# The scan's loads move one step ahead, 20 expert tiles run inside the scan, and all gathers move into the gating stage

## The chip, the core and the metric

One Trainium2 chip, one of its cores. The metric is the device time of one execution in microseconds (us); of the kernel before, three runs have a median of 1688.37 us (1687.68 to 1689.65).

## What is computed

Two gated layers on 8 sequences of 512 tokens with 128 features, in fp32. Layer 0, which the change touches, cut to what matters:

```python
xn = layernorm(x)
# branch 1: delta rule over 16 chunks of 32 tokens, state S carried from chunk to chunk
att = (I + strictly_lower(beta * k @ k.T)) ** -1          # per chunk
u, w = att @ v, att @ kb                                  # kb = beta * k
for n in range(16):
    u_adj = u[n] - w[n] @ S
    o[n]  = q[n] @ S + lower(q[n] @ k[n].T) @ u_adj
    S     = S + k[n].T @ u_adj
o = mix of (fir_short(v), fir_long(v), o, v) by a softmax gate; rmsnorm; @ W_o
# branch 2: each token goes to its 2 best of 8 experts
out = sum_e combine[:, e] * (gelu(xn @ w1[e] + b1[e]) @ w2[e] + b2[e]) + shared expert
x = x + branch1 * silu(branch2)
```

Layer 1 (attention, product keys) follows and is not touched.

## The kernel before

Each engine runs one program that is written out by hand, in order; engines wait for each other on semaphores. SP (SyncE) and POOL (GpSimd) issue the DMAs.

**Expert tiles.** The routed tokens are sorted by expert into 39 tiles (`NTL`) of 256 rows in `xs_d`. A tile takes three parts on TensorE: `rows_turn` (L1146, transposes the rows), `tile_hidden` (L1154, eight matmuls at L1162) and `tile_out` (L1166, L1172 and L1174). ScalarE answers each: a copy, four Gelus, a copy. SP's `tile_next(j)` (L859) then waits until tile j is through, loads the weights (four DMAs) and the rows of tile j+4 and stores tile j to `ys_d`. The first `NTB` = 23 tiles run as a batch ahead of the scan, the other 16 inside it. From tile `ONE_SLOT` = `NTB` - 4 on, the hidden layer has one buffer instead of two, because the keys of the scan take the other one.

**The scan**, 16 steps, each for all 8 sequences at once. On TensorE a step has four blocks of 16 matmuls with 64 columns: `step_so(n)` (L1218, state and output), the two halves of `step_kv(n+1)` (L1200; keys at L1207, values at L1214) and `step_m(n+2)` (L1187, the chunk's inverse, at L1197). Between them stand four places for tile parts (`tile_part`, L1228, and on ScalarE L1456), numbered 4n to 4n+3 through the scan; part k is part k % 3 of tile `NTB` + k // 3. VectorE does `state_back(n)` (L1769: a transpose at L1772, a masked product at L1774), four of the 13 filter taps of the step (`add_taps`, L1785), `step_back(n+1)` (L1778, at L1781), and the other nine taps. `step_so(n+1)` needs `state_back(n)` and `step_back(n+1)`. GpSimd spreads the keys of a step into a block matrix (`keys_spread`, L990).

**What sets the order of the scan's loads.** SP goes through them in order, with two buffers of each kind. In turn i it issues the inverse of step i+2 (`inverse_in`, L907, four DMAs), its keys (`keys_in`, L899), the values of step i+1 (`values_in`, L902, four DMAs at L904), and then `tile_next` for the tiles that end in step i (`TAIL`, L284):

```python
for n in range(2, NCH + 1):
    if n < NCH:  # waits for step_m(n-2) and keys_spread(n-2)
        inverse_in(n, n % 2); keys_in(n, n % 2)
    if n >= 3:   # waits for step_kv(n-3)
        values_in(n - 1, (n - 1) % 2)
    for k in TAIL[n - 2]: tile_next(k)
```

TensorE takes the values of step i+1 in step i. `tile_next` waits for `tile_out`, so turn i starts when the last tile that ends in step i-1 is through.

**Gathers and mix.** When all tiles are stored, GpSimd gathers each token's two expert rows back (`gathers(n)`, L999: four indirect DMAs at L1006, 16 sets in all) and VectorE adds them to the shared expert with their weights (`mix(n)`, L1798: four operations at L1806). The buffer of sets 0 to 7 (`yg[0]`) lies where the expert weights and later the products of the gating stage lie; that of sets 8 to 15 lies where the scan's keys and queries lie. Sets 0 to 7 are gathered from step `LATE` = 13 on; VectorE mixes them from step 14 on and after the last tap, and waits until all eight are in before the gating stage begins (L1825). Sets 8 to 15 come in the first four turns of the gating stage.

**The gating stage** is a pipeline over the 8 sequences (`body` on each engine): gate logits, softmax (`gate_weights`), weighting of the four paths (`weigh`), sums on GpSimd (`fuse_sum`, L1021), the rms norm (reciprocal at L1877), projection, residual. ScalarE applies the silu to the mixed experts in two halves (`gate_half`, L1517), in `body(1)` and `body(5)`.

Of the kernel before, what the change touches and what calls it, by code (L numbers as in the profile page):

```python
# [34 lines left out]
NTB = 23  # L35
# [46 lines left out]
def gated_two_layer_kernel(nc, a, out):  # L82
# [13 lines left out]
    with ctx:  # L96
# [107 lines left out]
        def staggered(eng, lead, follow):  # L204

            lead(0, 0)
            with eng.Fori(0, (NB - 2) // 2) as pair:
# [40 lines left out]
        yg = [RW[:, 4 * SW:8 * SW].rearrange("p (s q k d) -> p s q k d", s=8, q=2, k=2),  # L248
              RK[:, 0:4 * SW].rearrange("p (s q k d) -> p s q k d", s=8, q=2, k=2)]
# [33 lines left out]
        LATE = 13  # L283
        TAIL = [[NTB + k // 3 for k in range(4 * n, 4 * n + 4) if k % 3 == 2 and NTB + k // 3 < NTL] for n in range(NCH)]  # L284

# [528 lines left out]
        def _(sp):  # L814
# [107 lines left out]
            for n in range(2, NCH + 1):  # L922
                if n < NCH:
                    sp.wait_ge(S("sc_m"), n - 1)
                    inverse_in(n, n % 2)
                    sp.wait_ge(S("sc_k"), n - 1)
                    keys_in(n, n % 2)
                if n >= 3:
                    sp.wait_ge(S("sc_kv"), n - 2)
                    values_in(n - 1, (n - 1) % 2)  # L930
                for k in TAIL[n - 2]:
                    tile_next(k)
# [8 lines left out]
        def _(pool):  # L941
# [57 lines left out]
            def gathers(n):  # L999
# [3 lines left out]
                for q in range(2):  # L1003
                    for k in range(2):
                        col_ = k * NT + 2 * n + q
                        pool.indirect_dma_start(yg[n // 8][:, n % 8, q, k, :], None, ys_d,  # L1006
                                                bass.IndirectOffsetOnAxis(ap=slot[:, col_:col_ + 1], axis=0)).then_inc(S(f"y_back{n % 4}"), 16)
            pool.wait_ge(S("ya_mm"), NB + 1)
            for n in range(NCH):
                keys_spread(n)  # L1010
                if n == LATE:
                    pool.wait_ge(S("ys_out0"), 16 * ((NTL + 1) // 2))
                    pool.wait_ge(S("ys_out1"), 16 * (NTL // 2))
                if LATE <= n < LATE + 4:
                    gathers(2 * (n - LATE))
                    gathers(2 * (n - LATE) + 1)
            for n in range(2 * (NCH - LATE), 8):
                gathers(n)
            pool.wait_ge(S("sc_o"), NCH + CREDIT)

            def fuse_sum(b, r):  # L1021
# [5 lines left out]
                pool.tensor_tensor(oT[:, r], mC[:, 0], mC[:, 2], ALU.add).then_inc(S("fz_add"), 1)  # L1027
            for b in range(NB):
                if b < 4:
                    gathers(8 + 2 * b)  # L1030
                    gathers(9 + 2 * b)
                fuse_sum(b, b % 2)
# [3 lines left out]
        def _(pe):  # L1036
# [163 lines left out]
            def step_kv(n, r):  # L1200
# [7 lines left out]
                mm.then_inc(S("sc_km"), 1)  # L1208
                pe.wait_ge(S(f"ld_vs{r}"), 64 * (n // 2 + 1))
# [18 lines left out]
            def tile_part(k):  # L1228

                j = NTB + k // 3  # L1230
                if j < NTL:
                    if k % 3 == 0:
                        rows_turn(j, pb[5])
                    elif k % 3 == 1:
                        tile_hidden(j, 0)
                    else:
# [4 lines left out]
            step_kv(0, 0)  # L1241
# [3 lines left out]
            for n in range(NCH):  # L1245
                r = n % 2
                step_so(n, r)
                tile_part(4 * n)
                if n + 1 < NCH:
                    step_kv(n + 1, 1 - r)  # L1250
                tile_part(4 * n + 1)
                if n + 2 < NCH:
                    step_m(n + 2, r)
                tile_part(4 * n + 2)
                tile_part(4 * n + 3)
# [59 lines left out]
        def _(act):  # L1315
# [140 lines left out]
            def tile_part(k):  # L1456
                j = NTB + k // 3
                if j < NTL:
                    if k % 3 == 0:
                        rows_back(j, pb[5])  # L1460
                    elif k % 3 == 1:
                        tile_hidden(j, 0)
                    else:
# [9 lines left out]
            for n in range(NCH):  # L1473
# [5 lines left out]
                tile_part(4 * n)  # L1479
                tile_part(4 * n + 1)  # L1480
                if n + 2 < NCH:
                    m_back(n + 2)
                tile_part(4 * n + 2)
                tile_part(4 * n + 3)
# [32 lines left out]
            def gate_half(k):  # L1517
                act.wait_ge(S("mixed"), (k + 1) * NT)
                half = acc[:, k * (NT // 2):(k + 1) * (NT // 2), :]
# [431 lines left out]
```

## Time and profile before

| | |
|---|---|
| median of 3 runs | 1688.37 us |
| the profiled execution | 1696.88 us, span of its trace 1695.1 us, mean granted TensorE clock 0.826 of full speed |
| TensorE matmuls, weight loads | 1317.4 us (78%), 1031.6 us (61%) busy |
| VectorE, ScalarE, GpSimd | 1199.8 us (71%), 796.4 us (47%), 833.1 us (49%) busy |
| batch of 23 tiles | 338 to 490 us of the span |
| scan with 16 tiles | 490 to 824 us |
| gating stage up to layer 1 | 854 to 1000 us |
| layer 1 | 1000 to 1695 us |

How to read it: durations below come from this one execution, which took 8.5 us (0.5%) more than the median. A row of a timeline gives the start in the span, the duration, the engine and line, what was done, how often, and in brackets how long the engine had been idle and who ended that. Matmul durations overlap a little, so the distance between two starts is what a block costs. The granted clock has two levels here, 0.5 (1.2 GHz) and 1.0 (2.4 GHz) of full speed; a number between them is a mean over both.

### The profile page before, as it was taken

The page shows a single profiled execution, that of the slowest core. Times are in us where ns is not written, and L with a number is a line of the kernel's source. Part 1 is how long each engine was busy: PE and PEld are TensorE (multiplying, and loading weights), DVE is VectorE, ACT ScalarE, POOL GpSimd, SP SyncE. Part 2 cuts the span into 40 slices and gives each one's busy share as a digit, 9 for nine tenths or more (in the row PEclk, how much of TensorE's full clock was granted, in tenths as well). Part 3 has the DMA queues.
Part 4 walks back from the last instruction along what each step waited for, and adds up shares of the span by engine and source line. Part 5 has one row for each costly group of instructions (what it writes and reads, how often), then busy time and mean ns, then how long its engine had stood idle before and what let it go on. Part 6 is the DMA issues. An engine that isn't in the chain of part 4 may idle for free.

```text
span 1695.1 us, 22588 instructions
## 1 busy us (share of the span) xinstructions
PE 1317.4 (78%) x6854; PEld 1031.6 (61%) x6854; DVE 1199.8 (71%) x2307; ACT 796.4 (47%) x1143; POOL 833.1 (49%) x548
## 2 busy tenths in 40 slices
PE   4967878679898887988867757887887877887773
PEld 2435545457787776878645445656666666666573
DVE  4555555599705666366869755558999999999996
ACT  3543354233321211111156525457777877877762
POOL 0074432259310111014565200019999999999995
PEclk9976677588976877567779869998999999999987
DMA  6012211454642232222111020000000000000001
GB/s 217 4 44 57 52 40 34 98 165 130 183 123 52 62 81 63 64 48 54 31 37 38 15 69 1 0 1 1 1 1 1 0 0 1 0 0 1 1 1 50
DMA packets 176443, 77.14 MB, mean 46 GB/s; under 512 B 111420, under 2 KB 166628, under 8 KB 175972
## 3 DMA queue, kind: packets, MB, share of 16 engines
q1 hardware_dynamic: 170104, 62.91, 14.7%
q0 software_dynamic: 4496, 10.76, 2.1%
q10 hardware_dynamic: 1760, 2.49, 0.4%
q8 instruction: 37, 0.61, 0.2%
q14 instruction: 46, 0.38, 0.1%
HBM read 49.06 MB, written 27.07 MB: 45 GB/s over the span
## 4 chain that ended last, share of the span: by engine, by line
PE 42%; DVE 21%; issue 10%; ACT 10%; SPq 6%; POOL 5%; DMA 4%; DVEq 1%; ACTq 1%; POOLq 0%
DVE RW L799 7%; PE bank L1174 5%; PE bank L559 4%; ACT bank L667 4%; PE bank L1162 4%; PE bank L1105 3%; PE bank L546 3%; PE bank L1214 3%; DVE RP L771 3%; PE bank L1197 2%; POOL xs_d L953 2%; DVE RP L768 2%; DVE RF L1795 2%; PE bank L1172 2%; DMA RH<-xs_d 2%
## 5 line engine op out<-in xcount | busy, mean ns | idle before, releaser
L440 POOL TENSOR_TENSOR RW<-RW 128x1024 f32<-128x1024 f32 x256 | 495.2, 1971 | 179.0 <-ACT RW L649 147.8
L799 DVE SCALAR_TENSOR_TENSOR RW<-RW,RP,bank 128x1024 f32<-128x1024 f32 x256 | 313.3, 1277 | 22.1 <-ACT bank L667 21.5
L667 ACT ACTIVATE bank<-RW 128x1024 f32<-128x1024 f32 x256 | 260.3, 1026 | 63.3 <-DVE RW L799 54.5
L559 PEld LDWEIGHTS bank<-con,RW 128*128 128x128 f32 x2048 | 240.5, 147 | 70.7 <-DVE RW L799 36.4
L559 PE MATMUL bank<-con,RW 128*128 128x128 f32 x2048 | 268.1, 284 | 19.6 <-DVE RW L799 14.0
L994 POOL TENSOR_TENSOR RW<-RH,con 128x1024 f32<-128x1024 f32 x16 | 37.9, 2369 | 282.9 <-DMA RH<-klv_d 261.4
L1795 DVE SCALAR_TENSOR_TENSOR RF<-RV,small,RF 128x512 f32<-128x512 f32 x208 | 171.6, 825 | 6.3
L546 PE MATMUL bank<-RK 128*128 128x128 f32 x512 | 89.7, 347 | 89.1 <-DVE RK L787 89.1
L546 PEld LDWEIGHTS bank<-RK 128*128 128x128 f32 x512 | 82.7, 253 | 113.1 <-issue 84.6
L953 POOL DMA_INDIRECT xs_d<-RW,slot x64 | 65.3, 1020 | 98.7 <-DVE slot L1711 82.3
L1437 ACT ACTIVATE RH<-bank,eb 128x256 f32<-128x256 f32 x156 | 64.2, 470 | 96.1 <-PE bank L1162 81.7
L1174 PE MATMUL bank<-RW,RH 128*128 128x128 f32 x624 | 103.7, 317 | 0.0
L961 POOL TENSOR_TENSOR RP<-RK,con 128x512 f32<-128x512 f32 x32 | 40.7, 1280 | 127.9 <-PE bank L1087 67.2
L1162 PE MATMUL bank<-RH,RW 128*128 128x256 f32 x312 | 97.9, 470 | 2.3 <-issue 2.3
L1174 PEld LDWEIGHTS bank<-RW,RH 128*128 128x128 f32 x624 | 87.2, 216 | 10.8 <-issue 2.9
L1772 DVE STREAM_TRANSPOSE RS<-bank 128x256 f32<-128x256 f32 x15 | 6.7, 450 | 123.0 <-PE bank L1223 123.0
L1214 PE MATMUL bank<-RS,RW 128*128 128x64 f32 x256 | 52.7, 392 | 44.0 <-DMA RW<-klv_d 44.0
L1162 PEld LDWEIGHTS bank<-RH,RW 128*128 128x128 f32 x312 | 71.3, 240 | 15.1 <-issue 3.8
L1444 ACT ACTIVATE RH<-bank 128x256 f32<-128x256 f32 x39 | 15.0, 385 | 139.0 <-PE bank L1174 139.0
L1214 PEld LDWEIGHTS bank<-RS,RW 128*128 128x128 f32 x256 | 50.5, 302 | 45.2 <-DMA RW<-klv_d 45.2
L1087 PE MATMUL bank<-RK,RP 128*128 (+1 forms) x256 | 44.1, 338 | 37.5 <-POOL RP L961 37.4
L1087 PEld LDWEIGHTS bank<-RK,RP 128*128 128x128 f32 x256 | 41.8, 249 | 44.1 <-issue 43.1
(260 smaller groups left out, 2640.7 us busy)
## 6 DMA issues: line engine op xcount, KB each, us to landing
RW<-in_w SPq DMA_DIRECT2D x78, 256.0 KB
xs_d<-RS SPq DMA_DIRECT2D x1, 4992.0 KB, 17.0
RH<-xs_d SPq DMA_DIRECT2D x39, 128.0 KB, 2.4
ys_d<-RH SPq DMA_DIRECT2D x39, 128.0 KB, 2.4
klv_d<-RA SPq DMA_DIRECT2D x8, 512.0 KB, 5.3
RH<-klv_d SPq DMA_DIRECT2D x16, 256.0 KB, 3.5
RA<-in_x SPq DMA_DIRECT2D x4, 512.0 KB, 6.1
gram_d<-RA SPq DMA_DIRECT2D x8, 256.0 KB, 3.3
```

The source lines that it names most:

```text
L440: pool.tensor_tensor(Z[:, h].rearrange("p (i j) -> p i j", i=NK), sim[:, q % 2, h, 0, :].unsqueeze(2).to_broadcast([P, NK, NK]), sim[:, q ...
L546: mm = pe.matmul(pb[0][:, 0:D], Wt[:, q % 2, e, :], up[:, e, :], start=(e == 0), stop=(e == EB - 1))
L559: mm = pe.matmul(pb[2 + e // 4][:, (e % 4) * P:(e % 4 + 1) * P], Z[:, h, e * P:(e + 1) * P], ident, start=(h == 0 and e % 4 == 0), stop=(h ...
L667: act.activation(SG[:, h % RING, :], Z[:, h, :], ACT.Sigmoid).then_inc(S("sg_done"), 1)
L799: dve.scalar_tensor_tensor(Z[:, h, :], Z[:, h, :], t8[:, q % 2, h, 7:8], SG[:, h % RING, :], ALU.is_ge, ALU.mult).then_inc(S("mk_done"), 1)
L953: pool.indirect_dma_start(xs_d, bass.IndirectOffsetOnAxis(ap=slot[:, k * NT + t:k * NT + t + 1], axis=0), xn[:, t, :], None).then_inc(S("s ...
L1087: mm = pe.matmul(bank[:, i, 0:2 * C], KX[:, q % 2, i, :], kq[:, bass.ds(b * NCH + (q * 4 + i), 1), :, :].rearrange("p n s c -> p (n s c)") ...
L1162: pe.matmul(pb[b0 + m // 2][:, (m % 2) * TT:(m % 2 + 1) * TT], ew1[:, j % EWN, m * P:(m + 1) * P], xgT[:, j % 2, :], start=True, stop=True ...
L1174: mm = pe.matmul(y, hE[:, h_slot(j), m, q * P:(q + 1) * P], ew2[:, j % EWN, m, :], start=False, stop=(m == MB - 1))
L1214: mm = pe.matmul(so_ps[r][:, b, :], Vb[:, r, b, :], Mb[:, b, :], start=(b == 0), stop=False, skip_group_check=True)
L1437: act.activation(hE[:, h_slot(j), m, :], pb[b0 + m // 2][:, (m % 2) * TT:(m % 2 + 1) * TT], ACT.Gelu, bias=eb1[:, j % EWN, m:m + 1]).then_ ...
L1795: dve.scalar_tensor_tensor(dst, vT[:, b, k:k + L], col("fl", k), dst, ALU.mult, ALU.add).then_inc(S("fir"), 1)
```

## The change

`NTB` goes from 23 to 19 (and `ONE_SLOT` with it from 19 to 15), so 20 tiles stand in the scan, and the places for their parts are used up to the last of step 14. SP issues the inverse and the keys of a step one turn earlier and the values of a step one turn earlier, against the tiles' turns. `step_kv` is cut into `step_k` and `step_v`; a tile part stands between the two, and ScalarE's order follows. `LATE` goes: no gather stands in the scan. All 16 sets land in one buffer over the scan's keys and queries (`RK`), eight DMAs ahead of each `fuse_sum`; `mix` runs four sets at a time at the end of VectorE's `body(1)`, `body(3)`, `body(5)` and `body(7)`, and ScalarE applies the silu in four quarters (`gate_pair`) at the end of its bodies of the same numbers. The wait for 32 mixes ahead of the gating stage goes.

```diff
-NTB = 23
+NTB = 19
...
-        yg = [RW[:, 4 * SW:8 * SW].rearrange("p (s q k d) -> p s q k d", s=8, q=2, k=2),
-              RK[:, 0:4 * SW].rearrange("p (s q k d) -> p s q k d", s=8, q=2, k=2)]
+        yg = RK[:, :].rearrange("p (n q k d) -> p n q k d", n=NCH, q=2, k=2)
...
-        LATE = 13
-        TAIL = [[NTB + k // 3 for k in range(4 * n, 4 * n + 4) if k % 3 == 2 and NTB + k // 3 < NTL] for n in range(NCH)]
+        PARTS = [[divmod(k, 3) for k in range(4 * n, 4 * n + 4)] for n in range(NCH)]
+        TAIL = [[NTB + x[0] for x in PARTS[n] if x and x[1] == 2 and NTB + x[0] < NTL] for n in range(NCH)]
...
             sp.wait_ge(S("inv_out"), 16)
-            for n in range(2, NCH + 1):
-                if n < NCH:
-                    sp.wait_ge(S("sc_m"), n - 1)
-                    inverse_in(n, n % 2)
-                    sp.wait_ge(S("sc_k"), n - 1)
-                    keys_in(n, n % 2)
-                if n >= 3:
-                    sp.wait_ge(S("sc_kv"), n - 2)
-                    values_in(n - 1, (n - 1) % 2)
-                for k in TAIL[n - 2]:
-                    tile_next(k)
+
+            def keyed_in(n):
+                sp.wait_ge(S("sc_m"), n - 1)
+                inverse_in(n, n % 2)
+                sp.wait_ge(S("sc_k"), n - 1)
+                keys_in(n, n % 2)
+            keyed_in(2)
+            for n in range(NCH):
+                if n + 3 < NCH:
+                    keyed_in(n + 3)
+                if n + 2 < NCH:
+                    sp.wait_ge(S("sc_kv"), n + 1)
+                    values_in(n + 2, n % 2)
+                for j in TAIL[n]:
+                    tile_next(j)
...
             for n in range(NCH):
                 keys_spread(n)
-                if n == LATE:
-                    pool.wait_ge(S("ys_out0"), 16 * ((NTL + 1) // 2))
-                    pool.wait_ge(S("ys_out1"), 16 * (NTL // 2))
-                if LATE <= n < LATE + 4:
-                    gathers(2 * (n - LATE))
-                    gathers(2 * (n - LATE) + 1)
-            for n in range(2 * (NCH - LATE), 8):
-                gathers(n)
+            pool.wait_ge(S("ys_out0"), 16 * ((NTL + 1) // 2))
+            pool.wait_ge(S("ys_out1"), 16 * (NTL // 2))
             pool.wait_ge(S("sc_o"), NCH + CREDIT)
...
+            gathers(0)
+            gathers(1)
             for b in range(NB):
-                if b < 4:
-                    gathers(8 + 2 * b)
-                    gathers(9 + 2 * b)
+                if b + 1 < NB:
+                    gathers(2 * b + 2)
+                    gathers(2 * b + 3)
                 fuse_sum(b, b % 2)
...
             for n in range(NCH):
                 r = n % 2
                 step_so(n, r)
-                tile_part(4 * n)
+                tile_part(n, 0)
                 if n + 1 < NCH:
-                    step_kv(n + 1, 1 - r)
-                tile_part(4 * n + 1)
+                    step_k(n + 1, 1 - r)
+                tile_part(n, 1)
+                if n + 1 < NCH:
+                    step_v(n + 1, 1 - r)
+                tile_part(n, 2)
                 if n + 2 < NCH:
                     step_m(n + 2, r)
-                tile_part(4 * n + 2)
-                tile_part(4 * n + 3)
+                tile_part(n, 3)
...
-                tile_part(4 * n)
-                tile_part(4 * n + 1)
+                tile_part(n, 0)
+                tile_part(n, 1)
+                tile_part(n, 2)
                 if n + 2 < NCH:
                     m_back(n + 2)
-                tile_part(4 * n + 2)
-                tile_part(4 * n + 3)
+                tile_part(n, 3)
...
-            def gate_half(k):
-                act.wait_ge(S("mixed"), (k + 1) * NT)
-                half = acc[:, k * (NT // 2):(k + 1) * (NT // 2), :]
-                act.activation(half, half, ACT.Silu).then_inc(S("g_ready"), 1)
+            def gate_pair(k):
+                act.wait_ge(S("mixed"), (k + 1) * 4 * TPB)
+                pair = acc[:, 2 * k * TPB:2 * (k + 1) * TPB, :]
+                act.activation(pair, pair, ACT.Silu).then_inc(S("g_ready"), 1)
...
-                if isinstance(b, int) and b == 1:
-                    gate_half(0)
-                if isinstance(b, int) and b == 5:
-                    gate_half(1)
+                if b % 2 == 1 and b < NB:
+                    gate_pair(b // 2)
...
-                if LATE < n <= LATE + 4:
-                    mix(2 * (n - LATE) - 2)
-                    mix(2 * (n - LATE) - 1)
-            for k in range(2 * (NCH - LATE) - 2, 8):
-                mix(k)
-            dve.wait_ge(S("mixed"), 32)
...
                 if out_on:
-                    dve.wait_ge(S("g_ready"), 1 if b < 6 else 2)
+                    dve.wait_ge(S("g_ready"), b // 2)
                     gated_residual(b - 2)
-                if 2 <= b < 6:
-                    mix(4 + 2 * b)
-                    mix(5 + 2 * b)
+                if b % 2 == 1 and b < NB:
+                    for n in range(2 * b - 2, 2 * b + 2):
+                        mix(n)
```

## Rows read from the trace of the kernel before

**Rows 1.** Two stretches by engine: the batch of tiles, the scan with its tiles.
```profile
core 0: us, PE busy (x) PEld busy (x) DVE busy (x) ACT busy (x) POOL busy (x), PEclk, DMA share, GB/s
338.00:490.00 152.00, 128.98 (x690) 104.34 (x691) 113.64 (x128) 54.37 (x139) 81.83 (x75) 0.89 0.57 161
...
504.00:824.00 320.00, 269.76 (x1443) 249.32 (x1442) 192.34 (x237) 52.40 (x127) 50.50 (x29) 0.69 0.25 57
```
**Rows 2.** Who waited for whom: microseconds in total, times, longest.
```profile
PE bank L1214 <- DMA RW<-klv_d: 44.0, 8, 7.4
```
**Rows 3.** Timeline of SP, then of TensorE, around one stall (start, duration, what).
```profile
570.30 0.36 SPq L849 DMA_DIRECT2D RW<-in_w  x1
...
575.85 2.62 SPq L904 DMA_DIRECT2D RW<-klv_d  x4
...
580.52 3.68 PE L1214 MATMUL bank<-RS,RW 128*128 128x64 f32 x16 [7.44 <-DMA RW<-klv_d]
```
**Rows 4.** Timeline of TensorE: one step and one tile at 2.4 GHz.
```profile
626.08 1.90 PE L1207 MATMUL bank<-RS,RW 128*128 128x64 f32 x16
...
629.82 1.90 PE L1197 MATMUL bank<-RH,RW 128*128 128x64 f32 x16
631.55 1.95 PE L1162 MATMUL bank<-RH,RW 128*128 128x256 f32 x8
634.43 0.48 PE L1172 MATMUL bank<-eb,con 1*128 1x128 f32 x2 [0.93 <-ACT RH L1437]
...
637.34 1.90 PE L1223 MATMUL bank<-RK,RP 128*128 128x64 f32 x16
```
**Rows 5.** Timeline of TensorE: the last weight block before and the first after a clock fall.
```profile
712.24 0.48 PE L1172 MATMUL bank<-eb,con 1*128 1x128 f32 x2 [0.93 <-ACT RH L1437]
...
715.84 3.52 PE L1223 MATMUL bank<-RK,RP 128*128 128x64 f32 x16
```
**Rows 6.** Timeline of TensorE: hidden layers of tile 18 and tile 22, end of the batch.
```profile
457.34 1.89 PE L1162 MATMUL bank<-RH,RW 128*128 128x256 f32 x8
...
477.74 1.89 PE L1162 MATMUL bank<-RH,RW 128*128 128x256 f32 x8
```
**Rows 7.** Timeline of VectorE: the scan's first two steps and its end.
```profile
507.99 0.45 DVE L1772 STREAM_TRANSPOSE RS<-bank 128x256 f32<-128x256 f32 x1 [9.58 <-PE bank L1223]
...
525.92 0.45 DVE L1772 STREAM_TRANSPOSE RS<-bank 128x256 f32<-128x256 f32 x1 [5.64 <-PE bank L1223]
...
799.97 0.45 DVE L1772 STREAM_TRANSPOSE RS<-bank 128x256 f32<-128x256 f32 x1 [4.93 <-PE bank L1223]
...
814.35 0.44 DVE L1772 STREAM_TRANSPOSE RS<-bank 128x256 f32<-128x256 f32 x1
...
826.55 2.18 DVE L1806 SCALAR_TENSOR_TENSOR acc<-RW,scal,acc 128x128 f32<-128x128 f32 x8
828.65 10.19 DVE L1795 SCALAR_TENSOR_TENSOR RF<-RV,small,RF 128x512 f32<-128x512 f32 x13
```
**Rows 8.** Timeline of GpSimd: one key spread, two gathers.
```profile
809.96 2.34 POOL L994 TENSOR_TENSOR RW<-RH,con 128x1024 f32<-128x1024 f32 x1
...
833.67 1.27 POOL L1006 DMA_INDIRECT RW<-ys_d,slot  x1 [0.30 <-issue]
...
841.55 2.32 POOL L1006 DMA_INDIRECT RW<-ys_d,slot  x1 [0.30 <-issue]
```
**Rows 9.** Timeline of VectorE and ScalarE in the gating stage.
```profile
854.18 0.22 DVE L1833 TENSOR_TENSOR RH<-bank,rows 128x64 f32<-128x64 f32 x1
...
923.21 3.35 DVE L1877 RECIPROCAL RW<-RW 128x512 f32<-128x512 f32 x1
...
946.62 3.35 DVE L1877 RECIPROCAL RW<-RW 128x512 f32<-128x512 f32 x1 [2.76 <-ACT RW L1515]
...
961.77 3.35 DVE L1877 RECIPROCAL RW<-RW 128x512 f32<-128x512 f32 x1 [1.58 <-ACT RW L1515]
...
938.48 1.91 ACT L1520 ACTIVATE acc<-acc 128x2048 f32<-128x2048 f32 x1 [9.95 <-DVE acc L1806]
```

More of the change, by code:

```diff
@@ L1005, in gathers @@
                         col_ = k * NT + 2 * n + q
-                        pool.indirect_dma_start(yg[n // 8][:, n % 8, q, k, :], None, ys_d,
+                        pool.indirect_dma_start(yg[:, n, q, k, :], None, ys_d,
                                                 bass.IndirectOffsetOnAxis(ap=slot[:, col_:col_ + 1], axis=0)).then_inc(S(f"y_back{n % 4}"), 16)
@@ L1198, in step_m, with step_k @@
                 mm.then_inc(S("sc_m"), 1)
-            def step_kv(n, r):
+            def step_k(n, r):
                 pe.wait_ge(S("sc_mb"), n + 1)
@@ L1208, in step_kv, with step_v @@
                 mm.then_inc(S("sc_km"), 1)
+            def step_v(n, r):
                 pe.wait_ge(S(f"ld_vs{r}"), 64 * (n // 2 + 1))
@@ L1226, in step_so, with tile_part @@
                 mm.then_inc(S("sc_o"), 1)
[L1228 to L1232, printed above, removed]
+            def tile_part(n, at):
+                if PARTS[n][at]:
+                    j, kind = NTB + PARTS[n][at][0], PARTS[n][at][1]
+                    if j < NTL and kind == 0:
                         rows_turn(j, pb[5])
-                    elif k % 3 == 1:
+                    elif j < NTL and kind == 1:
                         tile_hidden(j, 0)
-                    else:
+                    elif j < NTL:
                         tile_out(j, pb[7])
@@ L1240, in _ @@
             pe.wait_ge(S("xt_ready"), NTB)
-            step_kv(0, 0)
+            step_k(0, 0)
+            step_v(0, 0)
             step_m(1, 1)
@@ L1454, in _, with tile_part @@
             tile_back(NTB - 1, pb[4])
[L1456 to L1459, printed above, removed]
+            def tile_part(n, at):
+                if PARTS[n][at]:
+                    j, kind = NTB + PARTS[n][at][0], PARTS[n][at][1]
+                    if j < NTL and kind == 0:
                         rows_back(j, pb[5])
-                    elif k % 3 == 1:
+                    elif j < NTL and kind == 1:
                         tile_hidden(j, 0)
-                    else:
+                    elif j < NTL:
                         tile_back(j, pb[7])
@@ L1805, in mix @@
                             dve.wait_ge(S("mixed"), 4 * n + q + 1)
-                        dve.scalar_tensor_tensor(acc[:, t, :], yg[n // 8][:, n % 8, q, k, :], tw[:, k, t:t + 1], acc[:, t, :],
+                        dve.scalar_tensor_tensor(acc[:, t, :], yg[:, n, q, k, :], tw[:, k, t:t + 1], acc[:, t, :],
                                                  ALU.mult, ALU.add).then_inc(S("mixed"), 1)
```

## The prediction

> **What bounds the kernel now.** I read the stages first. In the scan VectorE is busy 192 of 320 us and TensorE 270, but at a granted clock of 0.69, so neither is at its limit [rows 1]. The list of waits names the gap: eight of the sixteen value blocks wait for their values, 44.0 us in all [rows 2]. The two queues side by side say why: SP starts on a finished tile's weights at 570.30, gets to the values at 575.85 and is through at 578.47; TensorE, which wants them in this very step, starts 2.05 us after that, having stood 7.44 us [rows 3]. SP is not overloaded (8.2 us of issues there, against steps of some 20 us), it is asked too late. Third, the clock: the same block of 16 matmuls takes 3.52 us at 1.2 GHz and 1.90 at 2.4 [rows 4, 5]; the first block after the stall took 3.68 [rows 3], so each stall is also paid in slow matmuls.
>
> **What a step costs without the stalls.** On TensorE at 2.4 GHz, start to start: the two halves of the key and value step with a row turn 3.74 us, the inverse block 1.73, a hidden layer 1.95 (2.88 less the wait of 0.93), a tile's output 2.91 [rows 4]. Taking the state block as long as the inverse block, a step with 4/3 tiles is 3.52 + 1.73 + 1.73 + 4/3 x (0.22 + 1.95 + 2.91) = 13.75 us. On VectorE a step is 12.20 us by itself (814.35 to 826.55) and 14.38 when a key spread of 2.34 us runs beside its taps (799.97 to 814.35) [rows 7, 8]. In a full step the spread follows the value block and always meets taps. So VectorE sets the pace, at 14.38; the bounds are 13.75 (no meeting: TensorE's own time) and 14.54 (the whole 2.34 us lost). The late issue can't come back: SP's work for a tile and a step's transfers is 8.2 us, so 4/3 of that at most in a step, 10.9, under 14.4, and the new order asks a full step ahead; the buffers that it overwrites were freed in the step before, so the added distance meets no new wait. ScalarE's order keeps each answer behind its question; between hidden layer and output a block now stands, and the 0.93 us wait goes.
>
> **The change, part by part**, against the profiled execution (span 1695.1 us, 1696.88 in all, 8.5 above the median).
> - *Four tiles fewer in the batch.* Tiles 18 to 22 start their hidden layers from 457.34 to 477.74, 5.1 us each [rows 6]: -20.4 us. The single hidden buffer moves with them; those four tiles already run with it.
> - *The scan.* From the first state transpose to the end of the last taps: 507.99 to 838.84, 330.9 us [rows 7]. After: the first step as it was, since its transfers come early and the clock is low either way (507.99 to 525.92, 17.9 us), 14 steps of 14.38 = 201.3, the last 13 taps 10.2; in all 229.4. That is -101.4 us, with 2.1 us of mixes in it that leave the scan. The four added tiles fill places on TensorE that are already counted in its 13.75.
> - *The head of the gating stage.* Between last tap and first logits stand 15.3 us of mixes and of waits for gathers [rows 7, 9]. The logits need neither: -15.3 us. The first 16 gathers take 16 x 1.57 = 25 us [rows 8] from the last state block on; VectorE has the last taps, the logits, the softmax and the first weighting to do meanwhile, about as long, and then only the first sum waits, a few us at most. The last tile ends in step 14 and is stored under step 15, so the gathers' wait for it is covered too.
> - *The gating stage.* Eight more sets of mixes, four operations of 0.27 us each: +8.7 us [rows 7]. A silu call behind fresh mixes stops VectorE, because the exponentials of the next softmax are queued behind it on ScalarE: the turn with it takes 23.41 us (923.21 to 946.62), the next, without mixes, 15.15; less 2.2 us of mixes that is 6.1 for the wait, with the silu itself 1.91 of it [rows 9]. Before, one of two calls is so exposed; after, four, each with half the silu: 3 x 6.1 - 4 x 0.95 = +14.5. In all +23.2. Bounds: nothing for the waits, +8.7, to +27.
> - *Eight gathers ahead of each sum on GpSimd*, 8 x 1.57 = 12.6 us, wait every second turn for the first two mixes, with a sum queued behind them; that sum is wanted a silu, a softmax, a norm and a weighting later, about as long. Counted at nothing; gathers at the slowest row, 2.62 us, are a rival.
> - *The clock.* One fall in the trace came with no stall for a transfer: after a wait of 0.93 us and a tile's output at 2.4 GHz the next block took 3.52 us [rows 5]; the same wait before 634.43 let 2.4 GHz stand [rows 4]. A step at 1.2 GHz costs 13.75 x 3.52/1.90 = 25.5, 11.1 more than 14.38. I take one such step, an estimate between none and four: +11.1.
>
> Sum: -20.4 - 101.4 - 15.3 + 23.2 + 11.1 = -102.8 us. Off the median: **1585.5 us**.
>
> **Rivals.**
> - *The clock falls again and again.* TensorE now waits some 0.6 us in each step for VectorE. If such short idle times are enough, as after 711.3, some five steps are slow: +44 on the forecast, **1630**. For it speaks [rows 5], against it [rows 4]. The Trainium skill has a rule on this side (TensorE: Matmul & The Clock Gate, "A second HAM failure mode: psum-queue depth-cycling"): frequent micro-idles between groups of matmuls make the gate swing between its two clocks; by it this is the likelier case, and the trace has one instance for it and one against.
> - *The scan stays at 1.2 GHz, and the kernel gets slower.* The scan starts at the low clock, and no row shows what lifts it. If no tile's matmuls raise the clock, 14 steps cost 25.5 us in place of 14.38: -113.9 + 155.7 = +41.8, **1730**. It decides from 11 slow steps of the 14 on. Against it: the same blocks and tile parts did run at 2.4 GHz [rows 4], and tiles now stand in 15 steps of 16.
> - *Gathers become the bound.* If each of the 64 takes the 2.62 us of the slowest [rows 8], they need 168 us against 139 for seven turns of the gating stage (four of 23.4, three of 15.15): +29, **1615**. Against it: the other gather row has 1.57. The Trainium skill (SBUF — State Buffer, "SBUF: two separate sides") says that VectorE in a mode that takes both of its ports keeps GpSimd from writing the descriptors of such a DMA until the instruction ends; by that rule gathers slow down among the gating stage's VectorE work, which is this rival.
> - *The transfers are as late as before*, because SP still waits for a tile's output ahead of them. Then the scan keeps its stalls, the four tiles cost in it what they saved, 20.3, and the gating stage gives 7.9 back: **1696**, slower. Against it speaks [rows 3]: values issued 8 us into a step are wanted a step later.
>
> **How the numbers follow.** Forecast 0.66, repeated falls 0.17, gathers 0.08, slow scan 0.04, late transfers 0.05. The forecast's own range: no slow step (-11), steps at 13.75 (-9), to waits as bounded and a slow step more: 1565 to 1601. Taking in the repeated falls and the gathers gives 1563 to 1632; half of the repeated falls and the two slower cases are left out. Faster by over 0.2%: 0.66 + 0.17 + 0.08 = 0.91; slower 0.08; same 0.01 (0.2% is about what a measurement of this kernel can tell from no change).
>
> **What would show it.** Right: the value blocks wait for no transfer; the state transposes lie 14 to 15 us apart; the granted clock of the scan is near 1.0 and its end some 120 us earlier; the logits follow the last tap at once; four waits of VectorE for ScalarE behind mixes, of some 5 us each, in the gating stage. Wrong: a clock near 0.5 with TensorE busy (slow scan), value blocks that still wait for DMA (late transfers), VectorE waiting for gathers in the mixes (gathers).

## The result and the profile after the change

The changed kernel takes **1592.87 us**, the median of 4 runs (1585.22 to 1603.76), against 1688.03 us before: a ratio of 0.9447, 95% interval 0.9387 to 0.9507. The forecast was 1585.5 us with a range of 1563 to 1632. The profiled execution took 1593.85 us, of which the span is 1592.0.

In what follows lines are those of the changed kernel: the value block is L1216, the key block L1206, the state block L1225, a tile's hidden layer L1161 and its output L1171 and L1173, ScalarE's Gelus L1442, its copy of a step's outputs L1483, VectorE's state transpose L1776 and taps L1799. The page's busy time by engine, and the granted clock in 40 slices:

```profile
PE 1254.2 (79%) x6854; PEld 975.3 (61%) x6854; DVE 1212.2 (76%) x2307; ACT 798.2 (50%) x1147; POOL 836.9 (53%) x548
...
PEclk9976766767987899878888599989999988999986
```

Three stretches by engine: the batch, the scan to its last tap, seven turns of the gating stage.

```profile
core 0: us, PE busy (x) PEld busy (x) DVE busy (x) ACT busy (x) POOL busy (x), PEclk, DMA share, GB/s
338.00:468.00 130.00, 109.64 (x568) 88.52 (x568) 114.03 (x129) 45.09 (x114) 81.83 (x75) 0.85 0.58 163
478.00:725.00 247.00, 237.86 (x1554) 218.75 (x1554) 215.51 (x253) 63.56 (x153) 40.59 (x18) 0.86 0.36 84
742.91:882.50 139.59, 89.36 (x373) 53.78 (x371) 108.59 (x234) 73.57 (x80) 79.69 (x70) 0.82 0.12 34
```

Where the scan had VectorE busy for 60% of 320 us at a granted clock of 0.69 [rows 1], it now has it busy for 87% of 247 us (215.51 of 247) at 0.86. TensorE's waits from 450 to 760 us, total, times, longest:

```profile
PE bank L1171 <- ACT RH L1442: 8.7, 6, 3.1
PE bank L1293 <- ACT RW L1516: 8.5, 1, 8.5
PE bank L1171 <- ACT RH L1449: 2.3, 2, 2.0
...
PE bank L1270 <- ACT RA L1483: 0.5, 1, 0.5
```

The entry of 44.0 us for the values [rows 2] has no counterpart: no value block waits for a transfer. SP, then TensorE, around one of them, now without a wait:

```profile
582.54 2.62 SPq L903 DMA_DIRECT2D RW<-klv_d  x4
...
581.37 1.89 PE L1216 MATMUL bank<-RS,RW 128*128 128x64 f32 x16
...
597.34 1.90 PE L1216 MATMUL bank<-RS,RW 128*128 128x64 f32 x16
```

The issue at 582.54 follows the block at 581.37, whose buffer it refills, and the block after next is to read it; at the rate of [rows 3] (landed 2.05 us after the last issue) it is there at 587.2, 10 us before even the next block starts.

What took the place of the waits is the first entry of the list, 8.7 us in all. It is cheap by itself, but see what follows one of them. TensorE, ScalarE and VectorE in step 4:

```profile
541.49 1.95 PE L1161 MATMUL bank<-RH,RW 128*128 128x256 f32 x8
543.27 1.89 PE L1206 MATMUL bank<-RS,RW 128*128 128x64 f32 x16
543.70 0.44 DVE L1776 STREAM_TRANSPOSE RS<-bank 128x256 f32<-128x256 f32 x1
...
544.24 0.38 ACT L1483 ACTIVATE RA<-bank 128x256 f32<-128x256 f32 x1 [3.63 <-DVE RS L1776]
544.51 1.56 ACT L1442 ACTIVATE RH<-bank,eb 128x256 f32<-128x256 f32 x4
...
546.13 0.48 PE L1171 MATMUL bank<-eb,con 1*128 1x128 f32 x2 [0.96 <-ACT RH L1442]
546.54 2.08 PE L1173 MATMUL bank<-RW,RH 128*128 128x128 f32 x8
...
551.14 3.51 PE L1216 MATMUL bank<-RS,RW 128*128 128x64 f32 x16
...
562.88 0.45 DVE L1776 STREAM_TRANSPOSE RS<-bank 128x256 f32<-128x256 f32 x1 [4.95 <-PE bank L1225]
```

The hidden layer runs from 541.49. Its Gelus could follow at once, but ScalarE stands before the copy L1483, which waits for VectorE's transpose at 543.70, and VectorE is behind TensorE. The output then waits 0.96 us, and right after it TensorE runs at 1.2 GHz: 2.08 us for a block that takes 1.16 at 2.4, 3.51 for one of 1.89. The step takes 19.18 us where undisturbed ones take 14.17. The same happens in steps 1, 10 and 13. The state transposes lie at 478.31, 494.57, 514.58, 529.52, 543.70 and 562.88, then, after five steps of 14.2 to 14.95, at 634.51, 653.78, 668.72, 682.91 and 702.41: four steps of 19.2 to 20.0 us among the others. From 546.5 to 559 the granted clock is 0.50, and by 560.95 a block takes 1.89 us again. In step 7 the same wait of 0.96 us let 2.4 GHz stand. The sixth wait of the list, 0.93 us in step 14, was followed by a fifth fall, told below with the head of the gating stage.

In the gating stage the sums start 22.05, 15.14, 24.78, 15.15, 23.60, 15.13 and 23.74 us apart: every second turn holds ScalarE's Silu behind fresh mixes.

### The profile page after: what moved, and what is told of

It is laid out like the page before. It is cut to its first block, busy times and chain, and to the rows that moved or that the text cites. A ratio compares the mean times of both kernels' runs of the same rounds, so it can differ in the third digit from the quotient of the medians.

```text
span 1592.0 us, 22591 instructions
## 1 busy us (share of the span) xinstructions
PE 1254.2 (79%) x6854; PEld 975.3 (61%) x6854; DVE 1212.2 (76%) x2307; ACT 798.2 (50%) x1147; POOL 836.9 (53%) x548
## 4 chain that ended last, share of the span: by engine, by line
PE 39%; DVE 28%; ACT 11%; issue 10%; POOL 5%; SPq 3%; DMA 2%; ACTq 1%; DVEq 1%; POOLq 0%
DVE RW L798 8%; DVE RF L1799 5%; ACT bank L666 4%; PE bank L558 4%; PE bank L1173 4%; PE bank L1104 3%; DVE RP L770 3%; PE bank L1161 2%; PE bank L545 2%; POOL xs_d L956 2%; DVE RP L767 2%; PE bank L1270 2%; PE bank L535 2%; PE bank L488 2%; PE bank L1086 2%
## 5 line engine op out<-in xcount | busy, mean ns | idle before, releaser
L1799 DVE SCALAR_TENSOR_TENSOR RF<-RV,small,RF 128x512 f32<-128x512 f32 x208 | 184.2, 886 | 6.3
L997 POOL TENSOR_TENSOR RW<-RH,con 128x1024 f32<-128x1024 f32 x16 | 41.1, 2568 | 188.9 <-PE bank L1216 109.3
L1009 POOL DMA_INDIRECT RK<-ys_d,slot x64 | 69.6, 1088 | 64.9 <-PE bank L1225 40.6
L1173 PE MATMUL bank<-RW,RH 128*128 128x128 f32 x624 | 100.9, 311 | 0.0
L1442 ACT ACTIVATE RH<-bank,eb 128x256 f32<-128x256 f32 x156 | 63.6, 472 | 58.4 <-PE bank L1161 38.8
L1173 PEld LDWEIGHTS bank<-RW,RH 128*128 128x128 f32 x624 | 84.8, 211 | 10.4 <-issue 2.0
L1161 PE MATMUL bank<-RH,RW 128*128 128x256 f32 x312 | 88.8, 436 | 0.0
L1161 PEld LDWEIGHTS bank<-RH,RW 128*128 128x128 f32 x312 | 66.1, 223 | 9.6
L535 PE MATMUL bank<-xT,RK 128*128 (+1 forms) x128 | 66.2, 609 | 0.7 <-ACT RW L648 0.7
L1364 ACT ACTIVATE acc<-bank 128x512 f32 (+1 forms) x8 | 4.8, 597 | 119.4 <-PE bank L1104 119.4
```

The source lines that it names most:

```text
L535: pe.matmul(pb[1 - e % 2][:, :], down[:, e * P:(e + 1) * P], xT[:, seq(b)], start=True, stop=True).then_inc(S("a_mm"), 1)
L1009: pool.indirect_dma_start(yg[:, n, q, k, :], None, ys_d, bass.IndirectOffsetOnAxis(ap=slot[:, col_:col_ + 1], axis=0)).then_inc(S(f"y_back ...
L1161: pe.matmul(pb[b0 + m // 2][:, (m % 2) * TT:(m % 2 + 1) * TT], ew1[:, j % EWN, m * P:(m + 1) * P], xgT[:, j % 2, :], start=True, stop=True ...
L1173: mm = pe.matmul(y, hE[:, h_slot(j), m, q * P:(q + 1) * P], ew2[:, j % EWN, m, :], start=False, stop=(m == MB - 1))
L1799: dve.scalar_tensor_tensor(dst, vT[:, b, k:k + L], col("fl", k), dst, ALU.mult, ALU.add).then_inc(S("fir"), 1)
```

## The experiments

Each was timed against the kernel before in the same session, so ratios can be compared between sessions (before had 1687 to 1699 us in them).

**The transfers alone.** The kernel before, with this loop of SP in place of its own; 16 tiles stay in the scan, and gathers, mixes and TensorE's order stay.

```diff
-            for n in range(2, NCH + 1):
...
+            keyed_in(2)
+            for n in range(NCH):
+                if n + 3 < NCH:
+                    keyed_in(n + 3)
+                if n + 2 < NCH:
+                    sp.wait_ge(S("sc_kv"), n + 1)
+                    values_in(n + 2, n % 2)
```

> The kernel before with the new order of SP's transfers alone (inverses and keys three steps ahead, values two); 16 tiles stay in the scan, the gathers and 8 of the mixes stay in its last steps, and the order of TensorE's blocks stays. Theory (the late value transfers are what the scan lost its time to): no value block waits for a transfer any more, the steps go at about 14 us instead of 20.7, and the scan gives back the 101 us of the prediction less the 8.7 us of mixes that still stand in it: 1588 to 1608 us, 80 to 100 below before, about as fast as the full change. Rival (the transfers only pay together with the four tiles more, or with the value block split from the key block and put behind a tile part): less than 45 us below before, over 1643 us.

Measured: 1588.76 us, ratio 0.9377 (0.9317 to 0.9436). The theory holds, and more than that: no value block waits for a transfer, and the transfers alone are as fast as the full change, whose interval this one overlaps. The scan's steps go at 14.2 to 14.7 us but for three (17.1, 16.0, 16.2), and none takes 19. My reading is that the value block, joined to the key block, still stands between a hidden layer and its output; a run below bears on it. All that the change does beside SP's order brought nothing on balance.

**SP's old order in the changed kernel, and the same with the value block joined to the key block.** The first is the loop above undone; the second adds this:

```diff
                 if n + 1 < NCH:
                     step_k(n + 1, 1 - r)
-                tile_part(n, 1)
                 if n + 1 < NCH:
                     step_v(n + 1, 1 - r)
+                tile_part(n, 1)
                 tile_part(n, 2)
```

> The changed kernel with SP's order of before put back (values one step ahead, behind the keys of the step after); 20 tiles, the split block and the gathers of the changed kernel stay. Theory: the value blocks wait again, about every second one, by some 5 us each, and the clock falls with them: 1670 to 1705 us, 77 to 112 above the changed kernel. Rival (a value block that stands behind one tile part more starts later by that part, 2 to 4 us, so most of the wait is hidden even with late transfers): 1610 to 1655 us.

> The changed kernel with both SP's old order and the value block joined to the key block again, so that of the scan's part only the 20 tiles stay. It settles why the old order alone cost 36 us and not 77 to 112. Theory (the split hides most of a late transfer: the value block stands one tile part later): 7 to 9 waits for the transfers again, steps of 20 us in the mean, 1665 to 1700 us, 36 to 70 above the old order with the split. Rival (the split hides nothing; the rest was the gathers and mixes gone from the scan's end and the other tiles): as the old order with the split, 1620 to 1640 us.

Measured: 1628.75 us, ratio 0.9603 (0.9542 to 0.9665), with the split; 1662.74 us, ratio 0.9875 (0.9791 to 0.9958), joined. The waits for values, first with the split, then joined:

```profile
PE bank L1213 <- DMA RW<-klv_d: 24.8, 5, 6.4
```

```profile
PE bank L1213 <- DMA RW<-klv_d: 43.6, 9, 7.5
```

My theory of the first run fell and its rival stood: with late transfers the changed kernel lost only 36 us, because a value block that comes one tile part later meets its values in all but five steps. The second run confirms that it is the split: without it nine waits of 43.6 us are back, as in the kernel before. The medians are 34 us apart (2 under what was expected), the profiled spans 29 (1628.8, 1657.8), the ratios 0.0272 or 46 us. So the split is a second cure for the late transfers, worth about 30 to 45 us while they are late.

**Sixteen tiles in the scan.** The changed kernel with NTB at 23 in place of 19.

> The changed kernel with 23 tiles in the batch and 16 in the scan, as before. Theory (VectorE paces the scan, so the four tiles lie free beside it): the batch gets 20 to 22 us back, the scan stays within 5 us of its length, less one clock fall of 5 us in its last steps: 1605 to 1618 us, 12 to 25 above the changed kernel. Rival (TensorE paces the steps that have tile parts): the scan's last four steps get shorter by 2 us and more each and the three clock falls beside those tiles go, so that the sum comes to no change or to a gain: 1585 to 1600 us.

Measured: 1598.87 us, ratio 0.9431 (0.9364 to 0.9497), which can't be told from the changed kernel's; the time lies just inside the rival's range. But the rival's reason isn't the trace's. Its first transpose comes 28.3 us later (506.58, 478.31). To the fifteenth it takes 210.5 us against 224.1 (506.58 to 717.08, 478.31 to 702.41): two slow steps (19.24 and 19.22 us) in place of four, a last step of 12.20, and the rest at 14.2 to 14.9, with tiles or without, but for the first. Without tiles TensorE is down at 1.2 GHz (blocks of 3.62 us; the granted clock is 0.53 from 698 to 717), and those steps are no longer for it. From the fifteenth transpose to the logits it takes 22.3 us against 29.3. Most of what the batch lost came back in two places. Step 13 and the head, where parts of those four tiles stand in the changed kernel, give 14.3 us (7.3 and 7.0). The steps before, which carry the same tiles in both kernels but for step 12, give 6.3, because falls came in steps 1, 4 and 10 in the one execution and in 4 and 7 in the other. In the changed kernel's second profile (below) they came in 4, 7 and 10. So which steps fall differs between executions, and what the four tiles themselves cost in falls isn't shown by these two.

**Three cures for the new losses, with the changed kernel beside them.** The first puts ScalarE's copy behind the first tile part, the second joins the value block (the diff above) with the transfers ahead, the third moves the Silu:

```diff
+                tile_part(n, 0)
                 act.wait_ge(S("sc_o"), n + 1 + CREDIT)
...
                                ACT.Copy).then_inc(S("sc_oe"), 1)
-                tile_part(n, 0)
```

```diff
-                if b % 2 == 1 and b < NB:
-                    gate_pair(b // 2)
+                if b % 2 == 0 and 2 <= b <= NB:
+                    gate_pair(b // 2 - 1)
```

> The changed kernel once more, unaltered, so that the runs sent with it have it on the same chip. All theories: 1585 to 1600 us, 0.94 of before, with four or five steps of the scan at 19 to 20 us among steps at 14.2 us, each beside a tile output that waited for ScalarE's Gelus.

> The changed kernel with ScalarE's copy of a step's outputs, which waits for VectorE's transpose of the state, moved behind the first tile part of its step. Theory (every third step has a hidden layer in its first part and its output in the second; the copy holds ScalarE back from the Gelus until VectorE, which lags, has transposed; the output then waits 1 to 3 us and the clock falls for that step): the waits in steps 1, 4, 7, 10 and 13 go, the steps of 19 to 20 us with them, 15 to 25 us below the unaltered changed kernel. Rival (TensorE waits for VectorE in each step anyhow, and the clock falls wherever it idles; the output's wait only marks the place): the slow steps come elsewhere, within 6 us of the unaltered changed kernel.

> The changed kernel with the value block back behind the key block, ahead of the second tile part, as before the change; the transfers stay ahead. Theory (the split took 1.9 us of TensorE work out of the place between a hidden layer in the first part and its output in the second): with it back, the output waits 0 to 1.2 us, most falls go, and the time is 8 to 25 us below the unaltered changed kernel. Rival (the split is needed, or the falls have another cause): the same or slower, 0 to 10 us above the unaltered changed kernel.

> The changed kernel with the Silu of a pair of batch rows put at the end of ScalarE's next turn of the gating stage instead of the end of the turn whose mixes it needs. Theory (ScalarE stands in front of four fresh mixes and holds back the next turn's exponentials, so that a gated turn takes 24 us where its VectorE work is 17.5 us): the four gated turns fall to 17.5 to 20 us, the turns between rise from 15.1 to at most 18 us by the Silu and its two table loads; 8 to 26 us below the unaltered changed kernel. Rival (the gated turn is long by its 16 mixes on VectorE and GpSimd's gathers, ScalarE's wait lies beside them): less than 4 us below.

| kernel | us | ratio, 95% interval |
|---|---|---|
| changed kernel again | 1590.16 | 0.9417 (0.9375 to 0.9460) |
| copy behind | 1567.68 | 0.9293 (0.9248 to 0.9338) |
| blocks joined | 1577.71 | 0.9343 (0.9297 to 0.9389) |
| Silu behind | 1571.97 | 0.9314 (0.9269 to 0.9358) |

The changed kernel again showed three steps of 19.2 to 20.8 us, one fewer than expected. With the copy behind no step is slow in its profile: 15.5 us for the first, then 12.2 to 14.3, and the scan's mean granted clock is 0.98:

```profile
490.00:711.00 221.00, 217.30 (x1581) 198.10 (x1582) 212.46 (x255) 66.53 (x156) 41.51 (x20) 0.98 0.40 95
```

The same place in its scan, step 4:

```profile
546.51 1.95 PE L1161 MATMUL bank<-RH,RW 128*128 128x256 f32 x8
547.69 1.64 ACT L1442 ACTIVATE RH<-bank,eb 128x256 f32<-128x256 f32 x4 [2.07 <-PE bank L1161]
548.29 1.89 PE L1206 MATMUL bank<-RS,RW 128*128 128x64 f32 x16
548.72 0.44 DVE L1776 STREAM_TRANSPOSE RS<-bank 128x256 f32<-128x256 f32 x1
...
549.26 0.38 ACT L1484 ACTIVATE RA<-bank 128x256 f32<-128x256 f32 x1
550.12 0.48 PE L1171 MATMUL bank<-eb,con 1*128 1x128 f32 x2
...
553.03 1.90 PE L1216 MATMUL bank<-RS,RW 128*128 128x64 f32 x16
...
562.88 0.45 DVE L1776 STREAM_TRANSPOSE RS<-bank 128x256 f32<-128x256 f32 x1
```

The Gelus start 1.18 us after the hidden layer and not 3.02 (547.69 less 546.51; 544.51 less 541.49), the output follows the key block without a wait, and the value block takes 1.90 us in place of 3.51. The rival, by which the slow steps come elsewhere, is out: VectorE still sets the pace (its transposes from the third on wait for nobody), and the clock stands. It was the Gelus held up in ScalarE's queue. The medians are 22.5 us apart, the profiled spans 19.0: 19.8 less between the first and the fifteenth transpose (217.71 against 197.93) and 2.3 less in the head, where the logits now come 22.3 us after the last transpose, after a start 3.2 us later. The cure isn't whole. Where a hidden layer stands in the second part of a step, the moved copy is still ahead of its Gelus: once here it waited 3.88 us for VectorE and the output then 0.95, and the clock stood; in two of the later kernels with the same move such a wait of 0.94 and 0.95 us was followed by a fall.

Joining the blocks takes away the waits behind the copy, and it gives 12.5 us, the first step taking 19.6 us and others still 15.3 to 17.3. It brings back waits of 0.93 us in other steps, where the output stands directly behind its hidden layer again as in the kernel before; of six such waits four were followed by blocks of 2.7 to 3.5 us.

Moving the Silu takes the gated turns from some 24 to 19.1, 19.5 and 19.3 us (the first from 22.0 to 16.4) and lengthens two of the three plain ones to 16.6 and 17.4. From the first to the eighth sum that is 123.5 us in place of 139.2, and 18.2 in the medians, as the theory had it.

**Both moves; eight mixes in each turn; and that with 16 tiles.**

```diff
-                if b % 2 == 1 and b < NB:
-                    for n in range(2 * b - 2, 2 * b + 2):
-                        mix(n)
+                if b < NB:
+                    mix(2 * b)
+                    mix(2 * b + 1)
```

> The changed kernel with both moves: ScalarE's output copy behind the first tile part, and the Silu of a pair one turn later. Theory (the two losses lie in stages that follow each other, so the gains add): 22.5 + 18.2 us below the unaltered changed kernel's 1590.2, 1545 to 1555 us, 0.917 of before. Rival (the scan ends earlier, but the first gathers on GpSimd and their mixes then come late and take a part back): 1558 to 1568 us.

> Both moves, and eight mixes in every turn of the gating stage instead of sixteen in every second. Theory (a turn has 13.2 us of VectorE work in 15.1 us, so eight mixes of 0.27 us fill the idle 1.9 us, while sixteen lengthen the turn by 4 us): seven turns of 15.4 to 16.5 us in place of 16.4 to 19.5, 5 to 15 us below the kernel with both moves. Rival (the mixes stand in a chain in which each turn is long by what it holds, wherever they are): within 3 us of the kernel with both moves.

> Both moves and the even mixes, with 23 tiles in the batch and 16 in the scan. Theory (without the clock falls the four tiles of the scan are free beside VectorE, and cost 5.1 us each in the batch): 14 to 21 us above the same kernel with 20 tiles in the scan. Rival (TensorE paces the steps that have tile parts, and steps without them go at 12.2 us): 0 to 8 us above it, as between the two kernels with clock falls.

Measured: both moves 1554.15 us, 0.9201 (0.9161 to 0.9242); with even mixes **1548.52 us, 0.9172 (0.9148 to 0.9195)**; that with 16 tiles 1560.24 us, 0.9248 (0.9226 to 0.9269). The gains add. The even mixes take 8.4 us off the seven turns (123.09 to 114.73), 5.6 in the medians, where the intervals still touch; the turns are 15.3 to 17.4 us, longer than expected at the upper end. This is the fastest version here, below both kernels: 2.6 to 2.9% under the changed one (0.9172 against its 0.9417 and 0.9447). Four tiles in the scan are worth 11.7 us in it: less than the 14 to 21 of the theory, more than the rival's 8. In the two profiles the first transpose comes 24.4 us later with 16 tiles (503.28, 478.91), the first logits 20.8 later, the end 18.7 later; the profiled execution with 20 tiles was the fastest of its runs, which is 5 us of it. The two moves weren't tried in the kernel with the transfers alone, so what the split and the gathers' new place are worth once the losses are repaired is open. That the gathers stay in the scan with 20 tiles wasn't tried: by the code GpSimd would stand before them at step 13, waiting for a last tile that comes after key spreads still behind it in its queue.

**The key spread cut.** On the kernel with the copy behind; it leaves out most of the spread of the keys:

```diff
-                    Kb[:, n % 2].rearrange("p b (h c) -> p b h c", h=H),
-                    kl[:, n % 2, :, 0:C].unsqueeze(2).to_broadcast([P, NB, H, C]),
...
+                w = C if n < 2 else 2
+                    Kb[:, n % 2].rearrange("p b (h c) -> p b h c", h=H)[:, :, :, 0:w],
+                    kl[:, n % 2, :, 0:w].unsqueeze(2).to_broadcast([P, NB, H, w]),
```

> The changed kernel with the output copy moved and with GpSimd's spread of the keys cut to 2 of 32 columns from the third step on, so that the steps' keys are mostly stale: this leaves that part of the computation out. Theory of the prediction (a step's 14.2 us is VectorE's, 2 us of it its nine taps beside GpSimd's multiply; without it TensorE's own 13.75 us paces the step): steps of 13.6 to 13.9 us, 4 to 8 us below the copy moved alone. Rival (TensorE's 13.75 us was counted at a rate that it doesn't need, and VectorE alone paces): steps of 12.2 us as in the last step, which has no spread beside it, 20 to 28 us below the copy moved alone.

Measured: 1561.39 us, ratio 0.9263 (0.9232 to 0.9294), 6.3 under the copy moved alone (0.0030 by the ratio, 5 us; the intervals overlap). VectorE's transposes over three steps, and its nine taps in one:

```profile
545.17 0.45 DVE L1777 STREAM_TRANSPOSE RS<-bank 128x256 f32<-128x256 f32 x1 [1.36 <-PE bank L1226]
...
560.11 0.45 DVE L1777 STREAM_TRANSPOSE RS<-bank 128x256 f32<-128x256 f32 x1 [2.56 <-PE bank L1226]
...
572.32 0.44 DVE L1777 STREAM_TRANSPOSE RS<-bank 128x256 f32<-128x256 f32 x1
...
577.56 7.08 DVE L1800 SCALAR_TENSOR_TENSOR RF<-RV,small,RF 128x512 f32<-128x512 f32 x9
...
586.00 0.45 DVE L1777 STREAM_TRANSPOSE RS<-bank 128x256 f32<-128x256 f32 x1 [1.36 <-PE bank L1226]
```

Now VectorE waits for TensorE, and the steps go 14.94, 12.21, 13.68 us by the tile parts they hold, 40.83 in three: 13.61 a step. That is TensorE's own pace, which the prediction put at 13.75 for 4/3 tiles. The theory holds; the two engines are within 0.6 us of one another, so nothing more is to be had from VectorE alone.

## Why the prediction was right, and where its terms were off

- **What bounded the kernel** was right: late values. The transfers alone give the whole gain.
- **The batch, -20.4 us:** the scan's first inverse block starts at 468.22 in place of 489.72, -21.5. From there to the first transpose it took another 8.2 us less (10.09 against 18.27), so that the transpose comes 29.7 us earlier. That is luck of the execution: its first blocks ran at 2.4 GHz (1.90 to 1.97 us), while in the changed kernel's second profile they took 3.52 to 3.65, as in the kernel before, and the first transpose came at 487.15.
- **The scan, 229.4 us, with 11.1 more for one slow step:** measured 246.6 (478.31 to 724.9, the end of the last taps), 6 over the two together. VectorE does pace: an undisturbed step takes 14.17 us (14.38 forecast), and 12.20 in the last step of the runs in which it is undisturbed, which has no spread beside it (its own 19.50 here holds a fall). Nine taps take 9.01 us beside a spread, which itself takes 2.3 to 2.9 us here, and 7.04 without. The Trainium skill (SBUF — State Buffer, "SBUF: two separate sides") has VectorE with two SBUF inputs and a GpSimd operation that reads SBUF lock each other out for a whole instruction; the trace is near that, 1.97 of at least 2.3 us lost.
- **The failed step** is the sentence "between hidden layer and output a block now stands, and the 0.93 us wait goes". The block stands there in every third step as a key block of 1.9 us alone, where before a whole key and value step stood, and the Gelus are held up by ScalarE's copy behind a late VectorE. The waits became 0.96 to 3.15 us, and the clock fell after four of the five. Behind the last tile's hidden layer no block stands at all, because no inverse is left, and there the wait of 0.93 us stayed, with a fifth fall. TensorE's slack was put down as some 0.6 us a step spent waiting for VectorE; in the list it has no wait for VectorE in the scan, only these six, 8.7 us, for ScalarE. The statement that ScalarE's order "keeps each answer behind its question" looked at each queue alone; what mattered is that a copy nobody is in a hurry for stood ahead of Gelus that TensorE waits for. Two of the signs set down beforehand failed with it: the scan's granted clock is 0.86, not near 1.0, and the logits don't follow the last tap at once.
- **The clock term** was taken as one fall of 11.1 us; there were five, four of which made a step some 5 us longer (19.2 to 20.0 against 14.17): more often and each cheaper, since TensorE is back at 2.4 GHz within the step. The rival of repeated falls had the count right (some five) and the price wrong. Its evidence was also miscounted: the scan of the kernel before has four waits of 0.93 us, one followed by a fall (712.24) and three not (566.31, 634.43, 777.91), where the prediction set one against one. The Trainium skill (TensorE: Matmul & The Clock Gate, "A second HAM failure mode: psum-queue depth-cycling") has frequent micro-idles between groups of matmuls make the clock oscillate; the trace agrees as far as that five of the six waits here were followed by a fall, and one, in step 7, was not.
- **The head, -15.3 us:** the mixes and gathers went, but the logits waited for TensorE:

```profile
731.71 0.23 DVE L1831 TENSOR_TENSOR RH<-bank,rows 128x64 f32<-128x64 f32 x1 [6.80 <-PE bank L1278]
```

  That wait was forecast at nothing. With the copy behind, where no clock falls there, the logits follow the last transpose by 22.3 us, here by 29.3. Most of it is the fifth fall, behind the last tile's hidden layer:

```profile
708.91 1.95 PE L1161 MATMUL bank<-RH,RW 128*128 128x256 f32 x8
711.78 0.48 PE L1171 MATMUL bank<-eb,con 1*128 1x128 f32 x2 [0.93 <-ACT RH L1442]
...
715.52 3.51 PE L1225 MATMUL bank<-RK,RP 128*128 128x64 f32 x16
```

  From that output to the logits' matmuls TensorE took 17.9 us (711.78 to 729.64), with the copy behind 13.2 (694.44 to 707.63). The rest, I take it, is TensorE's lag out of step 13's fall; that wasn't separated.
- **The gating stage, +23.2 us:** from first logits to the eighth sum 129.43 us before (854.18 to 983.61) and 150.79 after (731.71 to 882.50), +21.4. The mechanism is shown by the moved Silu. ScalarE's wait and the Silu of the second gated turn:

```profile
777.27 1.28 ACT L1526 ACT_TABLE_LOAD   x1
789.61 1.06 ACT L1526 ACTIVATE acc<-acc 128x1024 f32<-128x1024 f32 x1 [11.06 <-DVE acc L1810]
790.68 1.28 ACT L1501 ACT_TABLE_LOAD   x1
791.98 0.24 ACT L1501 ACTIVATE RH<-RH 128x48 f32<-128x48 f32 x1
```

  VectorE had the input of the exponentials L1501 ready at 782.65; they come at 791.98.
- **The gathers, counted at nothing:** right. Most take 0.95 us and 0.30 between them, the first sum waits for VectorE alone, and no mix waits for a gather.
- **The sum, -102.8 us,** against a span that is 103.1 shorter. That the two agree so closely is luck, because errors offset one another: the batch and the start of the scan were better than forecast, the falls and the head worse. The medians lie only 95.2 apart: the 8.5 us by which the profiled execution of before stood above its median were taken off once more, but the changed kernel's profiled execution was within 1.0 of its own median.

## What to carry to other kernels

Before adding work that covers a wait, see whether the wait goes by asking earlier alone: here a transfer's place in its queue gave all, and the rest had to be repaired. When two engines run at nearly the same pace, read the third one's queue for operations that wait for the slower of the two and stand ahead of answers for the faster; moving one copy and one Silu back gave 22.5 and 18.2 us. Price a short wait of TensorE by the blocks after it, not by its own length.

## What was unexpected in the hardware

- After a wait of 0.96 us TensorE's clock fell in step 4 and not in step 7 of the same execution (546.13 above; in step 7 the next weights took 1.16 us, the value block 1.90):

```profile
594.43 0.48 PE L1171 MATMUL bank<-eb,con 1*128 1x128 f32 x2 [0.96 <-ACT RH L1442]
594.84 1.16 PE L1173 MATMUL bank<-RW,RH 128*128 128x128 f32 x8
```

  The length of the wait doesn't tell the two apart: in the changed kernel's second profile waits of 0.95, 0.97 and 1.09 us were followed by a fall, and one of 1.25 was not. What does is open; no run here varied it.
- An indirect gather takes GpSimd 0.95 us, but 3.72 when it is issued while VectorE's 16 mixes run: it starts at 786.70, in the mixes of 785.30 to 789.57, and ends 0.85 us after them. The row:

```profile
786.70 3.72 POOL L1009 DMA_INDIRECT RK<-ys_d,slot  x1 [2.77 <-DVE acc L1810]
790.72 0.95 POOL L1009 DMA_INDIRECT RK<-ys_d,slot  x1 [0.30 <-issue]
```

  The same mechanism as with the taps would explain it; that it is the cause was not tested.
